# Attention: VectorE's transpose of the rotated tile moved from behind the first to behind the third maximum of its step, ScalarE's high part from ahead of exponential 3 to ahead of exponential 5

## The chip, the core and the metric

The kernel runs on one core of a Trainium2 chip. Its engines work side by side, each on its own list of instructions in a fixed order, and wait for each other through semaphores: TensorE (PE in the rows) multiplies, VectorE (DVE) reduces and transposes, ScalarE (ACT) evaluates functions, GpSimd (POOL) does elementwise work, SyncE (SP) issues transfers. The metric is the device time of one execution in microseconds; the figure used is the median of several runs.

## The reference

Four layers follow each other on x of 8 x 512 x 256, each added to x: an attention over a second input, a feed-forward layer with ternary weights, an mLSTM layer, and a feed-forward layer with int8 arithmetic. Only the first one is touched. In short:

```python
qh = _apply_rope(q.reshape(b, 16, s, 16), cos, sin)      # q = layernorm(x)
kh = _apply_rope(ctx.reshape(b, 16, s, 16), cos, sin)    # k = v = ctx
scores = jnp.einsum('bhqd,bhkd->bhqk', qh, kh) * scale
scores = jnp.where(causal, scores, finfo.min)
out = jnp.einsum('bhqk,bhkd->bhqd', softmax(scores), vh)
x = x + out.reshape(b, s, d_model)
```

Queries and keys are normalised or scaled, rotated (the rope), multiplied, masked, put through a softmax and multiplied with the values.

## The kernel before, in words

Attention works on 32 tiles of 128 rows; one tile holds four heads of 512 positions. The function `steps` writes out a pipeline: step t does one stage for tile t, another for tile t+2, and so on, up to tile t+6. The steps from -6 to -1 fill the pipeline, then a loop of four steps a turn runs, and the last steps are written out again. Each engine has its own `step` function, and the order inside it is fixed by a small table of numbers (lines 270 to 278). Nothing is sorted at run time.

In step t the engines do this:

- **GpSimd** (`step`, L508): `add_out` of tile t-1 (L502 normalises the attention output, L505 adds it to x_sb), then `low_part` of tile t+5 (L497), then `rotate` of tile t+6 (L483, L484, L490, L491), which ends with the tile `rot`.
- **VectorE** (`step`, L410): eight maxima of tile t+2 over the masked scores (`maximum`, L386, numbers n = 0 to 7; a maximum is the row maximum over one slice of keys for two heads; slices grow, so maxima 0 and 1 read 128x256, 2 and 3 128x512, 4 and 5 128x768, 6 and 7 128x1024). Between them stand `turn_parts` of tile t+5 (the transpose of `rot` into `turned`, L378), `turn_out` of tile t-1 (the transpose of the output in PSUM, L400), the reciprocal of the softmax sums (L406), `max_low` of tile t+1 (L393, L394) and the statistics of x_sb (L408).
- **ScalarE** (`step`, L574): ten exponentials of tile t (`exps`, L571, numbers e = 0 to 9). Between them stand `high_part` of tile t+5 (L551, the f16 high half of `turned`, written into `parts`), `max_high` of tile t+1 (L564), the issue of the load of the values of tile t+3 (L557) and `prepare` of tile t+6 (L541, L543), which makes the `qk` that GpSimd rotates.
- **TensorE** (`step`, L664): the ten score products of tile t that the exponentials read (`exp_unit`, L645, L646), the eight of tile t+2 that the maxima read (`max_unit`, L627, L628), the turn of the row maxima of tile t+1 (L636), and four groups of products of probabilities and values (`weigh`, L659). Max products 0 and 1 stand ahead of score product 0, 2 ahead of 2, 3 ahead of 3, 4 ahead of 5, 5 ahead of 6, 6 ahead of 8, 7 ahead of 9; the last `weigh` of a tile stands ahead of score product 2 of the next step, the first ahead of 7, the second and third ahead of 9.
- **SyncE** (`step`, L294): the loads of tile t+3 from a scratch buffer (L313, L317), the stores of `parts` of tile t+4 into it (L324) and the maxima of tile t+1 (L329).

Both kinds of scores have two buffers in PSUM. So score product e waits for exponential e-2, and max product n for maximum n-2:

```python
wait(pe, exp_done, t.times(NE, e - 1))    # L642
wait(pe, max_done, t.times(NM, n - 1))    # L623
```

`turn_parts` waits for the four instructions of the rotation, `high_part` for `turn_parts`, `low_part` for `high_part`, and the store for both halves; `prepare` and `rotate` work one tile further on.

Of the kernel before, what the change touches and what calls it, by code (L numbers as in the profile page):

```python
# [162 lines left out]
def attention(nc, A, m):  # L163

    with ExitStack() as ctx:
# [104 lines left out]
        PV_ORDER, PV_NEEDS = (0, 1, 3, 2), (TH, 2 * TH, 2 * TH, NE)  # L270


        TURN_OUT, TURN_PARTS, MAX_LOW, ADD_OUT = 4, 1, 5, (4, 5)
        MAX_HIGH, HIGH_PART, PREPARE, LOAD_V = 4, 3, 6, 4
        TURN_MAX = 1
        POOL_OUT = 0
        MAX_BEFORE = [0, 0, 2, 3, 5, 6, 8, 9]
# [1884 lines left out]
def build(nc, A, out, upto=9):  # L2162
    with ExitStack() as ctx:
# [36 lines left out]
        with ExitStack() as first:  # L2200
            def sb(name, shape, dt=F32):
                return first.enter_context(nc.sbuf_tensor(name, shape, dt))

            m.fc_w = sb("fc_w", [P, DC, HID], BF16)
            m.fc_scale = sb("fc_scale", [P, HB])
            m.low_w = sb("low_w", [P, HID], BF16)
            m.v_w = sb("v_w", [P, DC, 2, P], F16)
            m.pj_w = sb("pj_w", [P, HB, D], BF16)
            attention(nc, A, m)
            if upto >= 2:  # L2210
                ternary_ffn(nc, A, m)
# [50 lines left out]
```

## Time and profile before

| what | value |
|---|---|
| median of 3 runs | 1061.38 us (1060.31 to 1062.08) |
| profiled execution, its own time | 1066.06 us |
| its span, first to last instruction | 1064.3 us |
| busy in the span: PE, DVE, ACT, POOL | 845.2, 807.7, 666.6, 383.2 us |
| idle of ACT ahead of the exponentials (L571), nearly all for PE | 84.2 us |
| idle of PE ahead of score products (L645), nearly all for ACT | 16.0 us |

The busy times are of the whole program. Attention takes roughly the first 400 us of it. In a row of a timeline the first number is the start in us from the span's start, the second the duration; two instructions that follow without a gap can overlap in these numbers, since the end includes the write-out, so the pace of an engine is read from start to start.

### The profile page before, as it was taken

The page shows a single profiled execution, that of the slowest core. Times are in us where ns is not written, and L with a number is a line of the kernel's source. Part 1 is how long each engine was busy: PE and PEld are TensorE (multiplying, and loading weights), DVE is VectorE, ACT ScalarE, POOL GpSimd, SP SyncE. Part 2 cuts the span into 40 slices and gives each one's busy share as a digit, 9 for nine tenths or more (in the row PEclk, how much of TensorE's full clock was granted, in tenths as well). Part 3 has the DMA queues.
Part 4 walks back from the last instruction along what each step waited for, and adds up shares of the span by engine and source line. Part 5 has one row for each costly group of instructions (what it writes and reads, how often), then busy time and mean ns, then how long its engine had stood idle before and what let it go on. Part 6 is the DMA issues. An engine that isn't in the chain of part 4 may idle for free. (4 is left out here: it accounts for less than half of the span.)

```text
span 1064.3 us, 19816 instructions
## 1 busy us (share of the span) xinstructions
PE 845.2 (79%) x6132; PEld 499.4 (47%) x6132; DVE 807.7 (76%) x1528; ACT 666.6 (63%) x1217; POOL 383.2 (36%) x362
## 2 busy tenths in 40 slices
PE   0379999999999985689899869489999997447756
PEld 0235545454445543245555644267666665312223
DVE  6757787877777877378878764747888888969978
ACT  4148787878787664467565345666555556368784
POOL 4455757566666210145445310063333331000000
PEclk9959999999999997699999979679898988769979
DMA  9436343434343400000000020000000000000013
GB/s 318 117 93 144 75 103 80 95 82 94 85 90 87 82 2 1 1 1 1 1 0 1 1 87 7 3 1 1 2 1 1 0 1 1 1 0 1 0 40 118
DMA packets 103493, 48.41 MB, mean 45 GB/s; under 512 B 75384, under 2 KB 98552, under 8 KB 103432
## 3 DMA queue, kind: packets, MB, share of 16 engines
q1 hardware_dynamic: 37384, 43.46, 14.0%
q10 hardware_dynamic: 66048, 4.20, 3.9%
q8 instruction: 31, 0.51, 0.2%
q14 instruction: 30, 0.25, 0.1%
HBM read 34.26 MB, written 12.58 MB: 44 GB/s over the span
## 5 line engine op out<-in xcount | busy, mean ns | idle before, releaser
L571 ACT ACTIVATE probs<-ps_exp,tile_scale 128x512 f32<-128x512 f32 x320 | 210.9, 679 | 84.2 <-PE ps_exp L646 79.1
L386 DVE TENSOR_REDUCE rowmax<-ps_max 128x2 f32<-128x256 f32 (+3 forms) x256 | 201.7, 810 | 27.1 <-PE ps_max L628 25.8
L627 PE MATMUL ps_max<-ks,qs 66*128 66x384 f16 (+3 forms) x512 | 131.8, 313 | 45.8 <-DMA qs<-zeros 26.3
L645 PE MATMUL ps_exp<-qs,ks 66*128 66x384 f16 (+3 forms) x512 | 135.9, 309 | 16.0 <-ACT probs L571 15.6
L1092 POOL TENSOR_TENSOR square<-relu 128x512 f32<-128x512 f32 x64 | 77.1, 1207 | 107.2 <-ACT relu L1060 102.2
L1612 ACT ACTIVATE gate_sb<-c_g,a_t 128x128 f32<-128x128 f32 x256 | 72.9, 368 | 62.2 <-PE c_g L1806 58.5
L628 PE MATMUL ps_max<-mask_qk,ident 128*128 128x128 bf16 x512 | 104.9, 227 | 0.0
L646 PE MATMUL ps_exp<-mask_kq,ident 128*128 128x128 bf16 x512 | 98.1, 223 | 0.0
L645 PEld LDWEIGHTS ps_exp<-qs,ks 66*128 66x128 f16 x512 | 50.7, 99 | 99.0 <-issue 41.8
L659 PE MATMUL ps_out<-probs,vs 128*32 128x512 f32 (+3 forms) x1024 | 91.4, 452 | 2.6 <-issue 1.5
L1796 PE MATMUL c_s<-q_diag,c_xT 128*128 128x512 f32 x128 | 76.2, 680 | 18.3 <-DVE pair L1654 14.2
L627 PEld LDWEIGHTS ps_max<-ks,qs 66*128 66x128 f16 x512 | 50.8, 101 | 80.2 <-DVE rowmax L386 30.7
L1120 DVE TENSOR_TENSOR relu<-square,relu 128x512 f16<-128x512 f32 x64 | 58.0, 938 | 35.4 <-ACT relu L1066 35.1
L1060 ACT ACTIVATE relu<-b_h,fc_scale 128x512 f32<-128x512 f32 x64 | 43.8, 684 | 53.3 <-PE b_h L1180 52.7
L1555 POOL TENSOR_TENSOR q_diag<-c_xT,own 128x2048 f32<-128x2048 f32 x15 | 55.4, 3698 | 54.4 <-ACT c_xT L1604 40.0
L502 POOL TENSOR_TENSOR att_n<-att,att_rec 128x256 f32<-128x256 f32 x32 | 19.8, 619 | 150.2 <-DVE att_rec L406 150.2
L1654 DVE TENSOR_TENSOR pair<-c_s,gate_sb 128x512 f32<-128x512 f32 x64 | 43.7, 683 | 39.1 <-ACT gate_sb L1612 22.4
L1817 PE MATMUL c_in<-vals,pair 128*128 128x33 f32 x512 | 67.8, 279 | 5.5 <-DVE total L1688 4.6
L1192 PE MATMUL b_o<-pj_w,relu 128*128 128x256 bf16 x512 | 63.9, 281 | 9.8 <-DVE relu L1120 9.8
L1817 PEld LDWEIGHTS c_in<-vals,pair 128*128 128x128 f32 x512 | 66.0, 202 | 7.9 <-DVE pair L1654 5.1
L1192 PEld LDWEIGHTS b_o<-pj_w,relu 128*128 128x128 f16 x512 | 50.9, 101 | 24.9 <-DVE relu L1120 9.0
L628 PEld LDWEIGHTS ps_max<-mask_qk,ident 128*128 128x128 bf16 x512 | 51.8, 101 | 0.0
(351 smaller groups left out, 1924.2 us busy)
## 6 DMA issues: line engine op xcount, KB each, us to landing
scratch<-parts SPq DMA_DIRECT2D x128, 64.0 KB, 2.4
qs<-scratch SPq DMA_DIRECT2D x64, 128.0 KB
ks<-scratch SPq DMA_DIRECT2D x64, 128.0 KB
c_sb<-in_ctx SPq DMA_DIRECT2D x8, 512.0 KB, 8.7
x_sb<-in_x SPq DMA_DIRECT2D x8, 512.0 KB, 8.8
vs<-in_ctx ACTq DMA_DIRECT2D x32, 128.0 KB, 3.3
out<-x_sb SPq DMA_DIRECT2D x8, 512.0 KB, 2.9
qs<-maxparts SPq DMA_DIRECT2D x64, 4.0 KB, 1.7
```

Source lines behind the costliest of these rows:

```text
L386: nc.vector.tensor_reduce(rowmax[:, t.slot2, :].rearrange("p (g i) -> p g i", i=QB)[:, 2 * h:2 * h + 2, i], ps_max[n % 2][:, :, 0:P * (i + ...
L571: nc.scalar.activation(probs[:, prob_slot(t, e), :], ps_exp[e % 2][:], ACT.Exp, scale=tile_scale[:, t.slot:t.slot + 1]).then_inc(exp_done, 1)
L627: nc.tensor.matmul(o, qs[:, t.slot, g, P * i:P * (i + 1)], ks[:, t.slot, g, 0:P * (i + 1)], start=True, stop=False)
L628: last = nc.tensor.matmul(o[:, P * i:P * (i + 1)], ident16[:], mask_qk[:], start=False, stop=True)
L645: nc.tensor.matmul(o, ks[:, t.slot, g, P * j:P * (j + 1)], qs[:, t.slot, g, P * j:POS], start=True, stop=False)
L646: last = nc.tensor.matmul(o[:, 0:P], ident16[:], mask_kq[:], start=False, stop=True)
L659: last = nc.tensor.matmul(ps_out[2 * AD * g:2 * AD * (g + 1), P * j:POS], vs[:, t.slot, g * QB + j, :], probs[:, prob_slot(t, e), col:col ...
L1092: nc.gpsimd.tensor_tensor(sq[:, n % 4, :], r[:, n % 4, :], r[:, n % 4, :], ALU.mult).then_inc(squares, 1)
L1192: last = nc.tensor.matmul(ps_o[half][:, i % 2, :], r2[:, t.slot, k, n, i * P:(i + 1) * P], m.pj_w[:, n, :], start=(k == 0 and n == 0), sto ...
L1612: last = nc.scalar.activation(gate_sb[:, u % 2, g, :], ps_g[u % 2][:, g, :], ACT.Exp, bias=m.a_t[:, j, bass.ds(t.row(HH * k + g), 1)])
L1796: nc.tensor.matmul(ps_s[u % 2][:], xT[:, t.slot, DC + k, cols], q_diag[:, t.slot, k, :, cols], start=True, stop=True).then_inc(scored, 1)
L1817: last = nc.tensor.matmul(ps_in[:, h * W:(h + 1) * W], pair[:, u % 4, g, :], vals[:, t.slot, j, h, :], start=True, stop=True)
```

## The change

Two numbers of the table are changed. `TURN_PARTS` is the n of the maximum ahead of which VectorE does `turn_parts`; `HIGH_PART` is the e of the exponential ahead of which ScalarE does `high_part`.

```diff
-        TURN_OUT, TURN_PARTS, MAX_LOW, ADD_OUT = 4, 1, 5, (4, 5)
-        MAX_HIGH, HIGH_PART, PREPARE, LOAD_V = 4, 3, 6, 4
+        TURN_OUT, TURN_PARTS, MAX_LOW, ADD_OUT = 4, 3, 5, (4, 5)
+        MAX_HIGH, HIGH_PART, PREPARE, LOAD_V = 4, 5, 6, 4
```

No instruction is added or taken away, and the lists of TensorE, GpSimd and SyncE are the same. On VectorE, in a step with all its parts, before (the rows begin with three maxima of one step and maximum 0 of the next):

```order
L386 TENSOR_REDUCE rowmax<-ps_max 128x2 x4
L378 STREAM_TRANSPOSE turned<-rot 128x512
L386 TENSOR_REDUCE rowmax<-ps_max 128x2 x3
L400 STREAM_TRANSPOSE att<-ps_out 128x512
L406 RECIPROCAL att_rec<-att 128x16
```

and now:

```order
L386 TENSOR_REDUCE rowmax<-ps_max 128x2 x6
L378 STREAM_TRANSPOSE turned<-rot 128x512
L386 TENSOR_REDUCE rowmax<-ps_max 128x2
L400 STREAM_TRANSPOSE att<-ps_out 128x512
L406 RECIPROCAL att_rec<-att 128x16
```

Maxima 1 and 2 stand ahead of the transpose of `rot` instead of behind it; only maximum 3 is left between it and the transpose of the output.

On ScalarE in the same step, before (beginning with exponentials 6 to 9 of one step and 0 to 2 of the next):

```order
L571 ACTIVATE probs<-ps_exp,tile_scale 128x512 x7
L551 ACTIVATE parts<-turned 128x512
L571 ACTIVATE probs<-ps_exp,tile_scale 128x512
L564 ACTIVATE maxparts<-ps_misc 16x128
L557 DMA vs<-in_ctx 128x16x16
L571 ACTIVATE probs<-ps_exp,tile_scale 128x512 x2
L541 ACTIVATE qk<-x_sb,nmr,rstd 128x256
L543 ACTIVATE qk<-c_sb,kscale 128x256
```

and now:

```order
L571 ACTIVATE probs<-ps_exp,tile_scale 128x512 x8
L564 ACTIVATE maxparts<-ps_misc 16x128
L557 DMA vs<-in_ctx 128x16x16
L571 ACTIVATE probs<-ps_exp,tile_scale 128x512
L551 ACTIVATE parts<-turned 128x512
L571 ACTIVATE probs<-ps_exp,tile_scale 128x512
L541 ACTIVATE qk<-x_sb,nmr,rstd 128x256
L543 ACTIVATE qk<-c_sb,kscale 128x256
```

The high part (L551) is now behind exponentials 3 and 4, `max_high` and the issue of the load, and ahead of exponential 5 and `prepare`.

The last place is step -1 on VectorE, while the pipeline fills and no output is turned yet; `kscale` is the last result of the scales that step -2 computes. Before:

```order
L360 TENSOR_SCALAR kscale<-kscale 128x7
L386 TENSOR_REDUCE rowmax<-ps_max 128x2
L378 STREAM_TRANSPOSE turned<-rot 128x512
L386 TENSOR_REDUCE rowmax<-ps_max 128x2 x4
L393 TENSOR_SCALAR tile_scale<-sscale 128x1
```

and now:

```order
L360 TENSOR_SCALAR kscale<-kscale 128x7
L386 TENSOR_REDUCE rowmax<-ps_max 128x2 x3
L378 STREAM_TRANSPOSE turned<-rot 128x512
L386 TENSOR_REDUCE rowmax<-ps_max 128x2 x2
L393 TENSOR_SCALAR tile_scale<-sscale 128x1
```

Two maxima that stood behind the transpose stand ahead of it.

## Rows read from the trace of the kernel before

**Rows 1.** Engines by stretch: start:end, length, busy time (instructions) each, TensorE clock granted, DMA.
```profile
199.00:252.00 53.00, 48.58 (x487) 26.46 (x485) 41.74 (x71) 41.82 (x72) 34.30 (x35) 1.00 0.40 89
358.00:382.00 24.00, 23.68 (x243) 12.92 (x242) 19.43 (x33) 15.94 (x26) 3.74 (x6) 1.00 0.22 42
62.00:75.00 13.00, 12.15 (x63) 6.32 (x61) 8.45 (x15) 7.09 (x12) 6.29 (x6) 0.50 0.34 74
```

**Rows 2.** TensorE timeline, one step: start, duration, operation, [idle before it <- releaser].
```profile
218.09 0.39 PE L645 MATMUL ps_exp<-qs,ks 66*128 66x512 f16 x1
...
218.87 0.28 PE L627 MATMUL ps_max<-ks,qs 66*128 66x256 f16 x1 [0.33 <-DVE rowmax L386]
...
220.94 0.34 PE L645 MATMUL ps_exp<-qs,ks 66*128 66x384 f16 x1 [0.50 <-ACT probs L571]
...
224.07 0.27 PE L645 MATMUL ps_exp<-qs,ks 66*128 66x256 f16 x1
...
228.64 0.39 PE L645 MATMUL ps_exp<-qs,ks 66*128 66x512 f16 x1
```

**Rows 3.** ScalarE timeline, the same step.
```profile
218.66 0.69 ACT L571 ACTIVATE probs<-ps_exp,tile_scale 128x512 f32<-128x512 f32 x1 [0.53 <-PE ps_exp L646]
219.24 1.07 ACT L551 ACTIVATE parts<-turned 128x512 f16<-128x512 f32 x1
219.99 0.39 ACTq L557 DMA_DIRECT2D vs<-in_ctx  x1
220.22 0.67 ACT L571 ACTIVATE probs<-ps_exp,tile_scale 128x512 f32<-128x512 f32 x1
...
220.94 1.24 ACT L571 ACTIVATE probs<-ps_exp,tile_scale 128x512 f32<-128x512 f32 x2
222.08 0.59 ACT L541 ACTIVATE qk<-x_sb,nmr,rstd 128x256 f32 x1
...
222.97 1.44 ACT L571 ACTIVATE probs<-ps_exp,tile_scale 128x512 f32<-128x512 f32 x2
```

**Rows 4.** VectorE timeline, the same step.
```profile
217.78 0.71 DVE L378 STREAM_TRANSPOSE turned<-rot 128x512 f32<-128x512 f32 x1 [1.06 <-POOL rot L491]
218.42 1.69 DVE L386 TENSOR_REDUCE rowmax<-ps_max 128x2 f32<-128x256 f32 x3
220.02 0.71 DVE L400 STREAM_TRANSPOSE att<-ps_out 128x512 f32<-128x512 f32 x1
...
228.37 0.71 DVE L378 STREAM_TRANSPOSE turned<-rot 128x512 f32<-128x512 f32 x1 [1.10 <-POOL rot L491]
```

**Rows 5.** GpSimd timeline, the same step.
```profile
222.61 1.45 POOL L497 TENSOR_TENSOR parts<-turned,parts 128x512 f16<-128x512 f32 x1
...
227.41 0.84 POOL L491 TENSOR_TENSOR rot<-rot_a,rot_b 128x256 f32<-128x256 f32 x1
```

**Rows 6.** Eight steps later: VectorE's transpose and ScalarE's high part in the timeline.
```profile
302.57 0.71 DVE L378 STREAM_TRANSPOSE turned<-rot 128x512 f32<-128x512 f32 x1 [1.32 <-POOL rot L491]
...
303.78 1.08 ACT L551 ACTIVATE parts<-turned 128x512 f16<-128x512 f32 x1
```

**Rows 7.** VectorE timeline, step -1, while the pipeline fills.
```profile
58.42 0.71 DVE L378 STREAM_TRANSPOSE turned<-rot 128x512 f32<-128x512 f32 x1 [4.92 <-POOL rot L491]
...
60.37 0.69 DVE L386 TENSOR_REDUCE rowmax<-ps_max 128x2 f32<-128x512 f32 x1 [0.32 <-PE ps_max L628]
```

**Rows 8.** A late step without transpose, high part and rotation: TensorE, then ScalarE.
```profile
364.90 0.39 PE L645 MATMUL ps_exp<-qs,ks 66*128 66x512 f16 x1
...
365.52 0.38 PE L645 MATMUL ps_exp<-qs,ks 66*128 66x512 f16 x1
...
366.12 0.34 PE L645 MATMUL ps_exp<-qs,ks 66*128 66x384 f16 x1 [0.16 <-ACT probs L571]
...
366.74 2.19 ACT L571 ACTIVATE probs<-ps_exp,tile_scale 128x512 f32<-128x512 f32 x3
```

**Rows 9.** The high part in the whole program: count, ns min/median/max, first and last start.
```profile
L551 ACT ACTIVATE parts<-turned x32: 1065/1077/1087, 18.8 to 345.8; 128x512 f16<-128x512 f32 x32
```

## The prediction

> **What bounds the kernel now.** I read the engines by stretch first, then the timelines of TensorE, ScalarE, VectorE and GpSimd over one step in the middle of attention, then the late steps in which the moved work is no longer there, and last the steps that fill the pipeline.
>
> By stretch, TensorE is busy 48.58 of 53.00 us in the middle and 23.68 of 24.00 in the late steps, at the full clock in both [rows 1]. So the middle steps hold about a twelfth of idle TensorE, and what is late there is a hand-over, not work.
>
> A step is 10.55 us: score product 2 starts at 218.09 and again at 228.64 [rows 2]. I call the first E and count from it. Two closed rings of waits have this length.
>
> Ring A goes over TensorE and ScalarE. Score product 2 at E releases exponential 2 at E+0.57; the high part follows at E+1.15, exponential 3 at E+2.13 [rows 3]. Its end, E+2.80, releases score product 5 at E+2.85, 0.05 later, after 0.50 us of idle TensorE [rows 2]. From there TensorE runs without a wait over score product 8 (E+5.98) to the next E. Nothing in this ring has slack. The other wait of TensorE, 0.33 us ahead of max product 3 for VectorE, is off it: it only eats into the 0.50.
>
> Ring B goes over VectorE and GpSimd. The transpose of `rot` starts at 217.78, after 1.06 us of waiting for GpSimd; maxima 1, 2 and 3 follow, and the transpose of the output at 220.02 [rows 4]. Reciprocal, normalising and adding lead to the low part at 222.61, and the rotation behind it ends at 227.41 + 0.84 = 228.25 [rows 5]. The next transpose starts at 228.37: 10.59 us, again with no slack. Eight steps on, transpose and high part stand 1.21 us apart instead of 1.46 (84.79 and 84.54 us for eight steps) [rows 6]: the rings run side by side, and B is the slower by about 0.03 us a step. So either move alone would leave a ring of 10.55 or more. Both together open both.
>
> **Part 1: the transpose behind maximum 2.** Maxima 1 and 2 leave ring B. The three maxima take 1.69 us to the end of the third, which alone takes 0.69 [rows 4, 7], so the first two take 1.00, and ring B becomes 10.59 - 1.00 = 9.59. They are done in the time that VectorE now waits for the rotation (1.06 to 1.10 us a step [rows 4]). Maximum 3 and the output transpose come about 1.0 us earlier against the rotation, and the 0.33 us of TensorE ahead of max product 3 goes. Cover: max product 2 needs only maximum 0, and stands ahead of score product 2 in TensorE's list. If it came late, the transpose would wait for it: at most the 1.00 us that ring B has just won. By itself the part is worth 0 in the middle steps, because ring A stays.
>
> **Part 2: the high part behind exponential 4.** I rebuild the chain from E with the paces of the rows. Exponential 2 stays at E+0.57. Max product 3 no longer waits, so score product 3 comes at E+0.62, as in the late step (364.90 to 365.52 [rows 8]), and exponential 3 at 0.62 + 0.57 = E+1.19. Score product 4 needs the end of exponential 2: 0.57 + 0.69 + 0.05 = E+1.31. Exponential 4 follows 0.62 later (366.12 to 366.74 [rows 8]), E+1.93; ScalarE itself, with the small `max_high` between, is ready at 1.19 + 0.72 = E+1.91 (220.22 to 220.94 [rows 3]). Then the high part at +0.57 (the pace of two exponentials, 1.24 - 0.67), E+2.50; exponential 5 at +0.98 (219.24 to 220.22), E+3.48; `prepare` at +0.57, E+4.05; exponential 6 at +0.89 (222.08 to 222.97 [rows 3]), E+4.94. Its end releases score product 8: 4.94 + 0.67 + 0.05 = E+5.66.
>
> Without that wait TensorE would be at score product 8 at about E+5.2: today's 5.98 less both waits, 0.83, plus about 0.05 that score product 4 now waits. So the wait for the high part does not vanish; it becomes one of about 0.45 us for exponential 6. From score product 8 to the next E is 228.64 - 224.07 = 4.57. New step: 5.66 + 4.57 = 10.23 us, above ring B's 9.59. Gain 10.55 - 10.23 = 0.32 us a step.
>
> Covers: the high part now ends at 2.50 + 1.07 = E+3.57, while the low part starts at E+4.52 today and some 0.4 earlier then, behind GpSimd's adding; GpSimd is not kept, with about 0.5 to spare. The transpose ends long before E+2.50. The store of `parts` is a step later in SyncE's list and waits for nothing new. The load issue of ScalarE (0.39 us) lies under the high part today (219.99 inside 219.24 to 220.31 [rows 3]); then only exponential 3 and `max_high` cover it.
>
> Steps: 32 high parts [rows 9], five while the pipeline fills, one in step 0, whose TensorE runs at the granted clock 0.50 (12.15 busy of 13.00 us [rows 1]) and which I count as 0; the last has no `prepare` behind it, so exponential 6 is ready 0.89 earlier and TensorE sets the step: 5.2 + 4.57 = 9.8, worth 0.7. The other 25 give 25 x 0.32 = 8.0. A hand-over differs by 0.05 to 0.1 us from step to step, so I hold 0.2 to 0.45 a step for possible: 5 to 11.
>
> **Part 3: filling.** In step -1 VectorE waits 4.92 us for the rotation with maxima 1 and 2 still to do; the transpose starts at 58.42 and maximum 3 at 60.37 [rows 7]. With both done in that wait, maximum 3 follows the transpose by its pace of 0.64 (217.78 to 218.42 [rows 4]), at 59.06: 1.31 us earlier. Step -2 has the same pattern, two in all: 2.6. The max products behind run at half clock and take some 0.2 back. The first exponentials then start about 2.4 earlier, still at clock 0.50; if the clock rises no earlier, up to half of this is lost. Bounds 1.2 and 2.6; I take 2.0, nearer the upper, since the rise follows steady work that then starts earlier.
>
> Sum: 8.0 + 0.7 + 2.0 = 10.7. The profiled execution (span 1064.3, own time 1066.06) would come to 1053.6 and 1055.4; it is 4.7 above the median of 1061.38, so the median goes to 1050.7. The later layers read what attention leaves, so the gain arrives there in full.
>
> **Rivals.**
>
> *All of the wait goes.* If exponential 6 is not late, TensorE sets the step at 9.8: 25 x 0.75 + 0.7 + 2.0 = 21, 1040. For it: the late steps, where TensorE hardly waits. Against it: they have no high part and no `prepare`, and the chain above is made of measured paces.
>
> *Nothing in the middle steps.* One ring stays near 10.5: ring B, if the transpose has to wait for maximum 2 as long as it waited for the rotation, or ring A, if exponential 6 is 0.3 later than I count. Then only filling is left: 1059 to 1061, say 1060. For it: two rings so close that a third of the same length would not show in this trace. The Trainium skill ("Perfetto Trace Analysis", Identifying the Most-Contended Engine) says to improve the engine with the highest occupancy first; that is TensorE, whose work is unchanged, so by it the gain is about 0. The same section does not take matmul busy time as the distance to the limit, and the 0.83 us of idle a step [rows 2] agrees with that.
>
> *Slower: the load issue comes into ScalarE's chain.* It stands between `max_high` and exponential 4 and has lost the high part that covered it. If its 0.39 us, and with it the 0.15 that `max_high` takes (0.72 less the pace of 0.57), were paid over again in full, the step would be 10.23 + 0.54 = 10.77: 25 x 0.22 = 5.5 slower, less 2.7 from the rest, 1064. It decides from 0.32 uncovered; above 0.43 the whole is slower. For it: the Trainium skill ("Perfetto Trace Analysis", DMA Instruction — HWDGE) has the issuing sequencer busy until the descriptors are made. Against it: today the issue starts 0.23 us ahead of exponential 3 on ScalarE, so the sequencer runs ahead of the engine [rows 3].
>
> **How the numbers follow.** Forecast 1050.7: 74 in 100, with a range of its own of 1047 to 1055. All of the wait: 7. Nothing: 12. Slower: 7. The range reaches from the forecast up to the third case, which leaves 14 out, and down by what the hand-overs leave open: 1046 to 1060. A measurement of this kernel can tell 0.2%, about 2.1 us, from no change. Faster by more: the first two cases, 81; within it: 12; slower: 7.
>
> **What would show it.** Right: steps of about 10.2 us in the middle; no wait ahead of max product 3 and none for ScalarE ahead of score product 5, but one of about 0.4 us ahead of score product 8; VectorE's transpose waiting for nothing or for max product 2, not for the rotation; exponential 3 in step 0 some 2 us earlier. Wrong: the transpose still behind GpSimd with a step of 10.5; exponential 4 more than 0.1 us behind `max_high`; score product 8 waiting as long as score product 5 does today.

## The result, and the profile after

The change makes the kernel faster. Run beside each other, before takes 1064.46 us (median of 10 runs, 1060.31 to 1069.6) and after 1054.64 us (10 runs, 1050.35 to 1059.88): a ratio of 0.9908, interval 0.988 to 0.9936, or 9.8 us. Forecast were 10.7 us, a ratio of 0.9899. The forecast time of 1050.7 was counted from a median of 1061.38 in three runs; in these ten, before lies 3.1 us higher and after 3.9 above the forecast. The runs of either kernel fall into two groups (before 1060 to 1062 and 1067 to 1070, after 1050 to 1055 and 1059 to 1060), and group against group the gain is 8 to 9 us.

First the stretches in the middle of attention, late in it, and while the pipeline fills; the columns are those of [rows 1].

```profile
199.00:252.00 53.00, 50.00 (x502) 27.39 (x503) 43.16 (x74) 43.00 (x73) 35.25 (x37) 1.00 0.40 91
349.00:373.00 24.00, 23.51 (x238) 13.23 (x236) 18.87 (x33) 17.40 (x30) 3.14 (x5) 1.00 0.32 69
62.00:75.00 13.00, 12.35 (x77) 6.88 (x81) 7.19 (x12) 7.83 (x13) 7.62 (x8) 0.60 0.51 118
```

In the middle TensorE's idle time fell from 4.4 of 53 us to 3.0. It did not go altogether; what is left is another wait. The timeline of TensorE over one step, in the columns of [rows 2], says which:

```profile
217.45 0.39 PE L645 MATMUL ps_exp<-qs,ks 66*128 66x512 f16 x1
217.73 0.27 PE L627 MATMUL ps_max<-ks,qs 66*128 66x256 f16 x1
...
218.75 0.34 PE L645 MATMUL ps_exp<-qs,ks 66*128 66x384 f16 x1 [0.24 <-ACT probs L571]
...
219.55 0.33 PE L645 MATMUL ps_exp<-qs,ks 66*128 66x384 f16 x1
...
223.17 0.28 PE L645 MATMUL ps_exp<-qs,ks 66*128 66x256 f16 x1 [0.34 <-ACT probs L571]
...
227.75 0.39 PE L645 MATMUL ps_exp<-qs,ks 66*128 66x512 f16 x1
```

E is now 217.45, the next one 227.75: a step of 10.30 us, where it was 10.55. The wait of 0.33 ahead of max product 3 (217.73) and the wait of 0.50 ahead of score product 5 (219.55) are gone. Score product 4 waits 0.24, and score product 8 waits 0.34 for exponential 6, which it did not do before.

ScalarE in the same step, beside [rows 3]:

```profile
218.01 1.26 ACT L571 ACTIVATE probs<-ps_exp,tile_scale 128x512 f32<-128x512 f32 x2 [0.59 <-PE ps_exp L646]
218.85 0.40 ACTq L557 DMA_DIRECT2D vs<-in_ctx  x1
219.17 0.25 ACT L564 ACTIVATE maxparts<-ps_misc 16x128 f16<-16x128 f32 x1
219.41 0.69 ACT L571 ACTIVATE probs<-ps_exp,tile_scale 128x512 f32<-128x512 f32 x1
220.00 1.08 ACT L551 ACTIVATE parts<-turned 128x512 f16<-128x512 f32 x1
220.99 0.67 ACT L571 ACTIVATE probs<-ps_exp,tile_scale 128x512 f32<-128x512 f32 x1
221.56 0.59 ACT L541 ACTIVATE qk<-x_sb,nmr,rstd 128x256 f32 x1
...
222.45 2.04 ACT L571 ACTIVATE probs<-ps_exp,tile_scale 128x512 f32<-128x512 f32 x3
```

The order is the forecast one. Exponential 4 starts at E+1.96, the high part at E+2.55, exponential 5 at E+3.54, `prepare` at E+4.11 and exponential 6 at E+5.00. The issue of the load now lies between exponentials 3 and 4, with no high part over it.

VectorE and the end of the rotation on GpSimd, beside [rows 4, 5]:

```profile
216.98 0.69 DVE L386 TENSOR_REDUCE rowmax<-ps_max 128x2 f32<-128x512 f32 x1 [0.58 <-PE ps_max L628]
217.59 0.70 DVE L378 STREAM_TRANSPOSE turned<-rot 128x512 f32<-128x512 f32 x1
218.27 0.69 DVE L386 TENSOR_REDUCE rowmax<-ps_max 128x2 f32<-128x512 f32 x1
218.88 0.70 DVE L400 STREAM_TRANSPOSE att<-ps_out 128x512 f32<-128x512 f32 x1
```

```profile
215.94 0.84 POOL L491 TENSOR_TENSOR rot<-rot_a,rot_b 128x256 f32<-128x256 f32 x1
```

The rotation ends at 216.78, 0.81 us ahead of the transpose, which waits for nothing on GpSimd any more. VectorE now waits for max product 2, ahead of maximum 2. Ring B is open.

While the pipeline fills, VectorE in step -1 (beside [rows 7]) waits 3.31 us for the rotation with maxima 1 and 2 already done, and its transpose starts 1.19 us earlier:

```profile
57.23 0.71 DVE L378 STREAM_TRANSPOSE turned<-rot 128x512 f32<-128x512 f32 x1 [3.31 <-POOL rot L491]
```

The first exponential starts at 64.4 instead of 67.1, the last one at 404.3 instead of 407.7: 2.7 us earlier at the start and only 3.4 at the end. Most of what the steps gained was lost again in one place. In step 2 of this execution TensorE waited for a transfer of the maxima, and its granted clock fell behind the wait (timeline of TensorE, and the stretch 88 to 100):

```profile
88.26 0.39 PE L645 MATMUL ps_exp<-qs,ks 66*128 66x512 f16 x1 [1.37 <-DMA qs<-maxparts]
```

```profile
88.00:100.00 12.00, 11.74 (x66) 5.96 (x67) 5.79 (x11) 7.04 (x12) 6.47 (x7) 0.57 0.38 79
```

A mean of 0.57 is the lower of the clock's two levels, 1.2 GHz, for most of 12 us. From exponential 5 to exponential 5, the two steps that it covers took 12.78 and 12.98 us instead of about 10.2. This execution, 1059.88 us, is the slowest of the ten, so it is not the one to check the sum by. A second profile of the same kernel was taken for that (below).

### The profile page after: what moved, and what is told of

Same layout as the page of the kernel before. It is cut to its first block and busy times, and to the rows that moved or that the text cites. A ratio compares the mean times of both kernels' runs of the same rounds, so it can differ in the third digit from the quotient of the medians.

```text
span 1058.2 us, 19795 instructions
## 1 busy us (share of the span) xinstructions
PE 845.7 (80%) x6111; PEld 500.9 (47%) x6132; DVE 809.4 (76%) x1528; ACT 666.3 (63%) x1217; POOL 383.4 (36%) x362
## 5 line engine op out<-in xcount | busy, mean ns | idle before, releaser
L386 DVE TENSOR_REDUCE rowmax<-ps_max 128x2 f32<-128x256 f32 (+3 forms) x256 | 204.0, 817 | 49.0 <-PE ps_max L628 46.8
L645 PE MATMUL ps_exp<-qs,ks 66*128 66x384 f16 (+3 forms) x512 | 139.6, 313 | 18.3 <-ACT probs L571 16.8
```

The costliest lines, as they stand in the source:

```text
L386: nc.vector.tensor_reduce(rowmax[:, t.slot2, :].rearrange("p (g i) -> p g i", i=QB)[:, 2 * h:2 * h + 2, i], ps_max[n % 2][:, :, 0:P * (i + ...
L645: nc.tensor.matmul(o, ks[:, t.slot, g, P * j:P * (j + 1)], qs[:, t.slot, g, P * j:POS], start=True, stop=False)
```

## Experiments

All but the two that work out registers early change only numbers of the tables that fix the order, or the place of one call; one is the changed kernel itself, run again.

**Either move alone.** The transpose behind maximum 2, the high part left where it was:

```diff
-        TURN_OUT, TURN_PARTS, MAX_LOW, ADD_OUT = 4, 1, 5, (4, 5)
+        TURN_OUT, TURN_PARTS, MAX_LOW, ADD_OUT = 4, 3, 5, (4, 5)
```

> Only VectorE's transpose moves (behind maximum 2); the high part stays ahead of exponential 3. Theory of two closed rings: ring B (VectorE and GpSimd) opens to 9.6 us, ring A (TensorE and ScalarE, over the high part) stays at 10.55, so the middle steps stay at 10.5 to 10.55 us, the transpose no longer waits for GpSimd, the wait of 0.33 us ahead of max product 3 is gone and the one of about 0.5 ahead of score product 5 stays. Only the filling of the pipeline gains, about 2 us: ratio to before 0.998 (0.994 to 1.001). Rival, VectorE's wait for the rotation was the bound by itself: steps near 10.3 and a ratio of 0.991 as with both moves.

Measured: 1061.2 us (12 runs), ratio 0.9969 (0.9938 to 1.0). TensorE over a step:

```profile
215.90 0.39 PE L645 MATMUL ps_exp<-qs,ks 66*128 66x512 f16 x1
...
218.76 0.34 PE L645 MATMUL ps_exp<-qs,ks 66*128 66x384 f16 x1 [0.59 <-ACT probs L571]
...
226.45 0.39 PE L645 MATMUL ps_exp<-qs,ks 66*128 66x512 f16 x1
```

The step is 10.55 us as before. The transpose no longer waits for GpSimd, but ring A is closed: score product 5 comes at E+2.86, as in [rows 2], and the time won ahead of max product 3 became a wait of 0.24 ahead of score product 4 and a longer one here, 0.59 instead of 0.50. What this kernel gains it gains while the pipeline fills, where its first exponential starts at 63.6.

The high part behind exponential 4, the transpose left where it was:

```diff
-        MAX_HIGH, HIGH_PART, PREPARE, LOAD_V = 4, 3, 6, 4
+        MAX_HIGH, HIGH_PART, PREPARE, LOAD_V = 4, 5, 6, 4
```

> Only ScalarE's high part moves (ahead of exponential 5); the transpose stays behind maximum 0. Two rings: ring A opens to 10.3, ring B stays at 10.57 and sets the step, because max product 3 and through it score products 3 to 5 wait for VectorE: steps of 10.55 to 10.6, the transpose still waits for GpSimd about 1 us, and TensorE's wait ahead of max product 3 grows. No gain in filling. Ratio 1.000 (0.997 to 1.004). Rival, the high part alone makes the gain: steps of 10.3, ratio 0.993.

Measured: 1068.03 us (12 runs), ratio 1.0005 (0.9972 to 1.0039). VectorE and TensorE:

```profile
213.01 0.71 DVE L378 STREAM_TRANSPOSE turned<-rot 128x512 f32<-128x512 f32 x1 [0.89 <-POOL rot L491]
```

```profile
213.49 0.39 PE L645 MATMUL ps_exp<-qs,ks 66*128 66x512 f16 x1
...
219.53 0.28 PE L645 MATMUL ps_exp<-qs,ks 66*128 66x256 f16 x1 [0.39 <-ACT probs L571]
...
224.11 0.39 PE L645 MATMUL ps_exp<-qs,ks 66*128 66x512 f16 x1
```

The step is 10.62 here, 10.60 on average over the loop. Score product 5 waits no more, but VectorE's transpose waits 0.83 to 0.89 us for GpSimd in every step of the loop: ring B sets the pace. The wait ahead of max product 3 did not grow, as part of the theory had it; it shrank to 0.15. So the two moves are worth 3.3 us (by an interval that just reaches 0) and nothing apart, and 9.8 together.

**What sets the new step.** The theory was: exponential 6, behind the high part, exponential 5 and `prepare`. So `prepare` goes an exponential later, which takes it out of that chain:

```diff
-        MAX_HIGH, HIGH_PART, PREPARE, LOAD_V = 4, 5, 6, 4
+        MAX_HIGH, HIGH_PART, PREPARE, LOAD_V = 4, 5, 7, 4
```

> Both moves, and ScalarE's prepare one exponential later (ahead of exponential 7, not 6). Theory, the new wait ahead of score product 8 (0.34 us) is for exponential 6, which stands behind the high part, exponential 5 and prepare: exponential 6 comes 0.9 us earlier, TensorE sets the step at about 9.85 us, 25 steps x 0.45 = 11 us under the changed kernel: ratio to before 0.981. Rival, the rotation then starts later and the transpose waits for GpSimd again (ring B closes): steps of 10.1 to 10.3 with VectorE's transpose waiting for the rotation, ratio 0.988 to 0.991.

Measured: 1048.8 us (6 runs), ratio 0.9815 (0.9765 to 0.9865).

```profile
217.67 0.39 PE L645 MATMUL ps_exp<-qs,ks 66*128 66x512 f16 x1
...
222.89 0.27 PE L645 MATMUL ps_exp<-qs,ks 66*128 66x256 f16 x1
...
227.55 0.39 PE L645 MATMUL ps_exp<-qs,ks 66*128 66x512 f16 x1
```

Score product 8 comes at E+5.22 with no wait, and the step is 9.88, 9.91 on average over the loop. What keeps it above the 9.73 of the written-out steps is not shown. The prediction had it at about E+5.2 without the wait, and the step then at 9.8.

The same edit on the kernel before, where exponential 6 is not on either ring:

```diff
-        MAX_HIGH, HIGH_PART, PREPARE, LOAD_V = 4, 3, 6, 4
+        MAX_HIGH, HIGH_PART, PREPARE, LOAD_V = 4, 3, 7, 4
```

> The kernel before with prepare one exponential later. With both moves of the change this shortened the step by about 0.4 us. Theory, prepare is on neither ring of before, since score product 8 does not wait there: no gain; the rotation behind it may start a little later, so ring B grows by 0 to 0.2: steps of 10.55 to 10.75, the transpose still waiting for GpSimd. Rival, prepare costs ScalarE wherever it stands: steps near 10.2.

Measured in one run of each: 1064.68 us, beside 1069.13 for before. The steps went from 10.55 to 10.61 in the middle (steps 8 to 19), with VectorE waiting longer for the rotation than in [rows 4]:

```profile
220.14 0.71 DVE L378 STREAM_TRANSPOSE turned<-rot 128x512 f32<-128x512 f32 x1 [1.34 <-POOL rot L491]
```

One run of each tells nothing of 4 us in the total; the steps show that the edit that gives 0.4 us a step behind the change gives nothing ahead of it.

**The load issue without its cover.** The prediction costed it at nothing. Moved to exponential 8, out of the chain:

```diff
-        MAX_HIGH, HIGH_PART, PREPARE, LOAD_V = 4, 5, 6, 4
+        MAX_HIGH, HIGH_PART, PREPARE, LOAD_V = 4, 5, 6, 8
```

> Both moves, and the issue of the load of the values (0.40 us of ScalarE's sequencer) moved from ahead of exponential 4 to ahead of exponential 8. In the changed kernel exponential 4 starts at E+1.96, 0.03 later than counted, and max_high 0.05 apart from it. Theory, the issue costs that: exponential 4 at E+1.91, steps of 10.25 instead of 10.32, ratio 0.001 lower than the changed kernel's 0.991. Rival, score product 4 releases exponential 4 and the issue costs nothing: steps of 10.32 unchanged.

Measured: 1055.55 us (6 runs), ratio 0.9892 (0.9841 to 0.9943), which doesn't tell it from after. The step does: it is 10.21 below and 10.20 on average over the loop, against 10.32.

```profile
217.93 0.39 PE L645 MATMUL ps_exp<-qs,ks 66*128 66x512 f16 x1
...
223.56 0.28 PE L645 MATMUL ps_exp<-qs,ks 66*128 66x256 f16 x1 [0.25 <-ACT probs L571]
...
228.14 0.39 PE L645 MATMUL ps_exp<-qs,ks 66*128 66x512 f16 x1
```

Score product 8 is at E+5.63 instead of E+5.72. The issue costs 0.12 us a step where it stands. On the kernel before the same move (`LOAD_V` from 4 to 8) should be worth nothing:

> The kernel before with the load of the values issued ahead of exponential 8 instead of 4. In the changed kernel this move shortened the step from 10.32 to 10.20 us. Theory, the issue costs only where no long instruction of ScalarE covers it: here the high part covers it, so the steps stay at 10.55 us. Rival, the issue costs wherever it stands: steps of about 10.45.

Measured in one run of each: 1062.46 us beside 1069.13, with steps of 10.54 to 10.56 in the middle. The steps alone would not show what the issue costs here, since exponential 4 is on neither ring of before. But on ScalarE itself exponential 4 starts 0.73 us behind exponential 3 in this run (222.31 to 223.04), and 0.72 behind it with the issue in place [rows 3]: under the high part the issue was free.

**What of the issue costs it.** The steps -6 to 3 and the last ones are written out; the 20 between them are turns of a loop. The written-out steps behind the loop take 10.15 to 10.17 in after and in load8 alike, so there the issue is free without a cover too. In the loop a load has register instructions ahead of it (line of the load's issue, after):

```profile
L557 ACTq DMA_DIRECT2D vs<-in_ctx x32: 374/392/436, 26.6 to 361.5; - x32
L557 ACTq FUSED_REGOPS  x20: 42/52/57, 115.5 to 311.6; - x20
L557 ACTq MOVE vs<-in_ctx x20: 29/29/29, 115.6 to 311.6; - x20
```

A written-out step of after, with no such instructions, goes faster from the pair of exponentials 2 and 3 to exponential 4, 1.35 us where the looped one above takes 1.40, and its issue starts 0.70 behind exponential 2 instead of 0.84:

```profile
341.41 1.30 ACT L571 ACTIVATE probs<-ps_exp,tile_scale 128x512 f32<-128x512 f32 x2 [0.51 <-PE ps_exp L646]
342.11 0.38 ACTq L557 DMA_DIRECT2D vs<-in_ctx  x1
...
342.76 0.66 ACT L571 ACTIVATE probs<-ps_exp,tile_scale 128x512 f32<-128x512 f32 x1
```

So the register values of the load's address and wait, and of the waits of `max_high`, were worked out earlier, ahead of exponential 2, where ScalarE idles; one short register instruction and the move stay at the load. Of the diff, the helper `snap` and the bodies of the two functions are left out:

```diff
+                    if e == 2:
+                        near, load = t.plus(1), t.plus(3)
+                        turned_count = snap(near.times(1, 1))
+                        row_free = snap(near.plus(-2).turns(32, RB, 1))
+                        free = snap(load.times(QB, QB * (1 - RB)))
+                        src = v_dram[load.n] if load.inside() else None
+                        at = src and bass.AP(src.tensor, src.offset if isinstance(src.offset, int) else act.snap(act.to_reg(src.offset)), src.ap)
...
-                        max_high(t.plus(1))
+                        max_high(near, turned_count, row_free)
...
-                        load_v(t.plus(3))
+                        load_v(load, free, at)
```

> The changed kernel, with the register values of the load's address, of the load's wait and of the two waits of max_high worked out ahead of exponential 2, where ScalarE waits 0.59 us, instead of between exponentials 3 and 4. In the traces so far the 20 steps of the counted loop take 10.29 to 10.35 with the load between exponentials 3 and 4 and 10.19 to 10.21 with it ahead of exponential 8, while the straight-line steps behind the loop take 10.15 to 10.17 with either. Theory R (it is the register instructions beside the issue, which only the loop has, that bring ScalarE's sequencer late): the loop's steps fall to 10.18 to 10.23, exponential 4 starts 1.88 to 1.91 behind score product 2, and attention ends 2 to 3 us earlier than in the changed kernel's traces. Rival I (it is the 0.40 us of the issue itself that has no cover): the steps stay at 10.29 to 10.35. By R the time is 1.5 to 3 us below the changed kernel's, which these rounds can hardly tell; the steps decide.

Measured: 1050.84 us (4 runs), ratio 0.9877 (0.9833 to 0.9922). ScalarE (the lines of the file have moved: L575 is the exponential, L561 the load):

```profile
222.04 1.27 ACT L575 ACTIVATE probs<-ps_exp,tile_scale 128x512 f32<-128x512 f32 x2 [0.58 <-PE ps_exp L657]
222.80 0.38 ACTq L561 DMA_DIRECT2D vs<-in_ctx  x1
...
223.35 0.69 ACT L575 ACTIVATE probs<-ps_exp,tile_scale 128x512 f32<-128x512 f32 x1
```

Exponential 4 now comes 1.31 behind exponential 2, and the loop's steps take 10.22 to 10.25, around the upper end of the 10.18 to 10.23 expected: of the 0.12 some 0.08 were the register instructions. The split is rough, since this edit also takes out those of `max_high`, which load8 leaves in place. The other 0.04 stayed with the load, which still has 0.07 us of register instructions ahead of it, so the rival is not shut out for that part. The Trainium skill ("Perfetto Trace Analysis", Sequencer Loop) has a sequencer take its instructions one after the other, queue those of the engine and carry out control instructions itself; the 0.08 agrees.

The same with `PREPARE` at 7:

> The same, with prepare an exponential later (ahead of exponential 7). With prepare there alone the loop's steps took 9.87 to 9.95 and the straight-line ones 9.72 to 9.75. R: 9.75 to 9.85 in the loop, ratio 0.979 to 0.983. I: 9.87 to 9.95, ratio 0.981 to 0.984. The steps decide here too.

Measured: 1045.29 us (4 runs), ratio 0.9811 (0.9768 to 0.9855). The loop's steps are 9.82 to 9.93, 9.87 on average, hardly below those of `prepare` alone (9.87 to 9.98, 9.91 on average). The expected 9.75 to 9.85 were missed: with exponential 6 off the ring the register instructions are worth 0.04 us a step.

**The lost step 2.** The transfer of the maxima stands behind the loads of the first weights in SyncE's list in step 1. The theory was that these loads make it late and so cost after several us. They were moved two steps ahead:

```diff
-                if isinstance(t.it, int) and t.n == 1:
-                    wts.load(sp)
...
+                if isinstance(t.it, int) and t.n == -1:
+                    wts.load(sp)
```

> The changed kernel, with the loads of the next layer's weights issued by SyncE in step -1 (where it waits 10 us and more) instead of at the start of step 1 (where they hold its list for 7.7 us). Theory, in the changed kernel the filling gain is given back there: score product 0 of step 2 waits 1.37 us for the maxima's transfer that is queued behind these loads, and the TensorE clock then falls to 0.5 for about 10 us, which costs some 5 us more. With the loads moved no wait for that transfer in step 2 and no second stretch at 0.5 near 90 us: 3 to 7 us under the changed kernel, ratio to before 0.985 (0.983 to 0.988), and a narrower spread of runs. Rival, the clock's fall is chance and has nothing to do with the wait: it recurs, ratio 0.990.

Measured: 1055.43 us (9 runs), ratio 0.992 (0.9893 to 0.9948). No gain. The same on before:

> The kernel before, with the same move of the weights' loads. Theory, its profile has no wait for the maxima's transfer in step 2 and no second stretch at 0.5, but its maxima of step 1 go out about 5 us after SyncE's own pace; it stands just on the edge, so some executions lose there: ratio 0.997 (0.993 to 1.000). Rival, no execution of before loses there: ratio 1.000.

Measured: 1065.56 us (12 runs), ratio 1.0002 (0.9973 to 1.0031). Nothing. And the changed kernel once more, unchanged, for a second profile:

> The changed kernel once more, for a second profile of it. Theory: the wait for the maxima's transfer at the start of step 2 recurs (1 to 2 us) and the stretch at clock 0.5 behind it too, about 89 to 100 us; steps of 10.3. Ratio 0.991. Rival, chance: one or both are gone.

Measured: 1053.79 us (7 runs), ratio 0.9908 (0.9875 to 0.9941). In its profile step 2 has no wait for the maxima, and TensorE runs there at the full clock:

```profile
88.00:100.00 12.00, 11.56 (x117) 6.10 (x114) 9.92 (x17) 9.58 (x17) 6.87 (x7) 1.00 0.47 115
```

The wait is something that some executions meet. It stood in the profiles of high_only (2.00 us) and load8 too, with the clock down behind it, and as 0.9 us in that of turn_only, where the clock stayed up; before has none. What brings it is open: the loads ahead of it are not shown to.

**All at once.** `PREPARE` at 7, `LOAD_V` at 8, the weights earlier:

> Both moves of the change, prepare ahead of exponential 7, the load of the values ahead of exponential 8, the weights' loads in step -1. If each removes its own wait: steps of 9.8 us (9.90 with prepare alone moved, 0.12 less without the load issue ahead of exponential 4, but not under TensorE's own 9.75), 25 steps x 0.75 = 19 us under before in the loop, 2 to 3 in filling and what the weights' loads give: ratio 0.977 (0.974 to 0.981). Rival, the rotation, which starts later behind prepare, holds the transpose again: steps of 9.9, ratio 0.981.

Measured: 1046.91 us (6 runs), ratio 0.9832 (0.9796 to 0.9868), with steps of 9.82 to 9.94. Expected was 0.977; it is no better than `prepare` alone. Any of the three versions with `PREPARE` at 7 beats both kernels, by 18 to 20 us against before; which is the best of them these runs don't tell.

## Why the prediction came out

**The bound.** Two closed rings of the same length was right. It was argued from one trace, and the two runs with one move each show it: 0.9969 with all its gain ahead of the middle steps, and 1.0005, with loop steps of 10.56 us on ring A alone and 10.60 on ring B alone.

**Part 1, the transpose.** The wait for the rotation and the one ahead of max product 3 went. The case that the prediction named under cover is there too: max product 2 comes late, and maximum 2, with the transpose behind it, waits 0.58 for it. That is inside the 1.00 that ring B won, and costs nothing.

**Part 2, the high part.** The chain was rebuilt from paces, each link to within 0.07 us: exponential 4 at E+1.93 (1.96 measured), high part 2.50 (2.55), exponential 5 3.48 (3.54), exponential 6 4.94 (5.00), score product 8 5.66 (5.72). Its new wait was forecast as 0.45 us; 0.34 are shown as idle, and from start to start it holds score product 8 back by 0.50 (E+5.72 against E+5.22 in prepare7).

That E+5.2 came out is in part luck, as two sizes in it cancel. The idle shown ahead of a score product is less than the wait costs: the small mask product ahead of it shows 0.22 us, but the next instruction starts 0.06 behind its start where nothing is waited for (217.67 to 217.73 in after). The two old waits, taken at their idle of 0.83, held TensorE back by 1.15 from start to start; the wait of score product 4, taken as about 0.05, holds it back by 0.40 (0.24 shown as idle).

The step that failed is the last sentence on covers, "then only exponential 3 and `max_high` cover it": they do not. The load issue was counted as 0 and took 0.12 us a step in the loop. It is the mechanism of the rival that ended slower, at under a quarter of its price of 0.54 and well below the 0.32 from which it decides. In the written-out steps behind the loop, where it is free, before takes 10.47 to 10.48 us and after 10.15 to 10.17: there the gain is 0.31, as forecast.

**Part 3 and the count.** The sum is laid out along score product 2 of the steps, in before and in the second profile of after: of step 1, of step 4 (the loop's first), of step 24 (the first behind the loop), of the last step with a high part, and of the one behind it.

```profile
81.10 0.39 PE L645 MATMUL ps_exp<-qs,ks 66*128 66x512 f16 x1
...
112.59 0.39 PE L645 MATMUL ps_exp<-qs,ks 66*128 66x512 f16 x1
...
323.76 0.39 PE L645 MATMUL ps_exp<-qs,ks 66*128 66x512 f16 x1
...
344.71 0.39 PE L645 MATMUL ps_exp<-qs,ks 66*128 66x512 f16 x1
...
355.19 0.39 PE L645 MATMUL ps_exp<-qs,ks 66*128 66x512 f16 x1
```

```profile
78.44 0.39 PE L645 MATMUL ps_exp<-qs,ks 66*128 66x512 f16 x1
...
109.10 0.39 PE L645 MATMUL ps_exp<-qs,ks 66*128 66x512 f16 x1
...
315.42 0.39 PE L645 MATMUL ps_exp<-qs,ks 66*128 66x512 f16 x1
...
335.75 0.39 PE L645 MATMUL ps_exp<-qs,ks 66*128 66x512 f16 x1
...
345.46 0.39 PE L645 MATMUL ps_exp<-qs,ks 66*128 66x512 f16 x1
```

The differences of the two columns, 2.66, 3.49, 8.34, 8.96 and 9.73, give the pieces:

| | forecast | measured |
|---|---|---|
| filling, to step 1 | 2.0 | 2.7 |
| steps 1 to 3, written out | 1.0 | 0.8 |
| 20 steps, the loop's | 6.4 | 4.85 |
| two written-out steps | 0.6 | 0.6 |
| the last with a high part | 0.7 | 0.8 |
| together | 10.7 | 9.7 |

So the written-out parts came about as forecast. The loop's steps gave 0.24 each instead of 0.32; with the registers early they give 6.5 us in all (108.90 to 313.55 in that run), the forecast amount. Filling gave a little more than its upper bound of 2.6: the first exponential starts 3.2 us earlier in this profile, 0.5 of it gone again by step 1. The mechanism is the forecast one: maximum 3 of step -1 starts 2.50 us earlier (57.87 in the first profile of after, 60.37 in [rows 7]), where 2.6 were counted. The size is rough, as score product 2 of step 1 lies at 81.1 to 83.0 us in the five profiles with the transpose where it was, and at 77.8 to 79.3 in the nine with it moved. The clock did rise earlier, which the prediction left open: the stretch 62 to 75 was granted 0.50 in before [rows 1], and 0.60 and 1.00 in the two profiles of after.

Of the 9.7 another 0.9 goes in the last steps: the last but one takes 12.18 us in this profile and 11.21 in before, at a mean granted clock of 0.72 in one and 0.85 in the other. Attention's last adding is at 408.6 instead of 417.4. Behind it the code is the same, and over the profiles it took from 641.2 to 647.4 us. The 1.0 us between attention's 8.8 in this pair of profiles and the medians' 9.8 lies within that.

**The rivals.** All of the wait gone did not come: it takes `PREPARE` at 7 as well, and then nearly does. Nothing in the middle steps did not come either. The Trainium skill ("Perfetto Trace Analysis", Identifying the Most-Contended Engine) has one improve the engine with the highest occupancy first; by busy time that was TensorE, at 79% of the span, its work left alone, and 9.8 us came from two moves on other engines. The trace bears out what the same section adds, that TensorE's matmul busy time does not measure the distance to the limit: the busy share of its weight loads, one of the two measures that the section takes in its place, is 47% in before, below VectorE's 76%, and one of the two moves is on VectorE.

## What to carry to other kernels

Follow the waits of a steady step until they close, on every engine, and compare the lengths of the rings: where two are as close as here (10.56 and 10.60 us), a move that opens one is worth nothing until the other is opened too, and the first one tried looks useless. A piece that leaves an engine's chain may have covered something small behind it; price that with the nearest row in the same kind of step, since a loop's register instructions can make dear what is free in written-out code. And an edit that gains nothing (`prepare` an exponential later, on before) is worth trying again once the bound has moved.

## What had not been expected of the hardware

A DMA issue of 0.38 to 0.40 us on ScalarE was free between two exponentials in written-out steps and cost 0.12 us a step in the loop; with most of its register instructions worked out earlier, 0.04. A wait of TensorE of 1.37 us for a transfer was followed by some 10 us at the lower clock in one execution and was absent from another of the same kernel; in turn_only a wait of 0.89 us at the same place was followed by no such fall (1.00 granted from 88 to 100 us). And some 61% of the span, with the same code throughout, took from 641.2 to 647.4 us from profile to profile, more than most of the steps discussed here are worth.
